# A megakernel of attention and a recurrent layer: transposes of normalized tiles moved from TensorE and VectorE to DMA

**Profiler page.** The page is one execution under the profiler, slowest core; times in us unless marked ns, Lnnn a source line. Parts: engine busy times, 40 slices in busy tenths (PEclk is TensorE's granted clock), DMA queues, the critical chain, the costliest instruction groups (busy, mean ns, idle before and its releaser), DMA issues.

```text
span 1344.0 us, 25955 instructions; the slowest of 8 cores (1332.8 to 1344.0 us)
## 1 busy us (share of the span) xinstructions
PE 1296.0 (96%) x8256; PEld 734.8 (55%) x8256; DVE 838.6 (62%) x1460; ACT 571.4 (43%) x1572; POOL 398.7 (30%) x874
## 2 busy tenths in 40 slices
PE   4999999999999999998999999999999999999995
PEld 2587777777777777453444444444444444444442
DVE  6358778999999976672645545445454452226887
ACT  1246666666666665562222222122222221212665
POOL 3025444555555533331100101001010110001876
PEclk9999999999999998999999999999999999999998
DMA  9989999766667768739322222222222213019878
GB/s 201 194 148 152 169 162 174 188 166 166 165 167 181 173 187 266 231 111 253 125 94 80 94 93 80 95 78 85 91 88 69 66 56 68 0 32 344 266 248 253
DMA packets 129445, 196.76 MB, mean 146 GB/s; under 512 B 72576, under 2 KB 82816, under 8 KB 126848
## 3 DMA queue, kind: packets, MB, share of 16 engines
q1 hardware_dynamic: 112976, 168.37, 41.3%
q0 software_dynamic: 16336, 26.74, 15.0%
HBM read 153.14 MB, written 79.69 MB: 173 GB/s over the span
## 4 chain that ended last, share of the span: by engine, by line
PE 90%; DMA 5%; DVE 2%; issue 1%; POOL 1%; SPq 0%; ACT 0%; DVEq 0%; another core or an unknown queue 0%; POOLq 0%; ACTq 0%
PE ps_big L322 16%; PE ps_s L437 10%; PE ps_big L449 10%; PE ps_s L449 10%; PE ps_big L437 10%; PE ps_big L310 8%; PE ps_big L350 7%; PE ps_big L333 3%; PE ps_s L508 3%; PE ps_big L508 2%; PE ps_o L508 2%; PE ps_o L386 2%; PE ps_s L369 2%; PE ps_t L399 1%; PE ps_t L415 1%; DMA xrb<-xr 1%
## 5 line engine op out<-in xcount | busy, mean ns | idle before, releaser
L995 POOL TENSOR_SCALAR pn<-p,rl 128x128 bf16<-128x128 f32 x512 | 181.7, 373 | 301.1 <-DVE rl L605 301.1
L880 ACT ACTIVATE p<-ps_s,nm 128x128 f32<-128x128 f32 x512 | 181.4, 366 | 119.0 <-DVE nm L609 113.2
L695 DVE SCALAR_TENSOR_TENSOR ti<-ti,tg 128x512 f32<-128x512 f32 x64 | 44.2, 690 | 139.5 <-ACT tg L931 139.5
L322 PE MATMUL ps_big<-xT,wq 128*128 128x256 bf16 x1024 | 123.6, 275 | 1.0 <-DMA wq<-wqT 1.0
L310 PE MATMUL ps_big<-wv,xT 128*128 128x512 bf16 x512 | 122.9, 388 | 0.2 <-DVE xT L568 0.2
L350 PE MATMUL ps_big<-wo,zT 128*128 128x512 bf16 x512 | 120.7, 379 | 0.8 <-ACT zT L891 0.8
L322 PE MATMUL ps_big<-xT,wk 128*128 128x256 bf16 x1024 | 121.2, 273 | 0.0
L322 PEld LDWEIGHTS ps_big<-xT,wq 128*128 128x128 bf16 x1024 | 98.7, 99 | 12.3 <-issue 1.2
L609 DVE TENSOR_REDUCE nm<-ps_s 128x4 f32<-128x512 f32 x128 | 88.4, 691 | 27.0 <-PE ps_s L369 24.2
L880 ACT ACTIVATION_READ_ACCUMULATOR p<-ps_s,nm 128x1 f32 x512 | 104.1, 203 | 0.0
L322 PEld LDWEIGHTS ps_big<-xT,wk 128*128 128x128 bf16 x1024 | 97.7, 98 | 10.7
(11 more groups left out here) (163 smaller groups left out, 2485.5 us busy)
## 6 DMA issues: line engine op xcount, KB each, us to landing
z_scr<-zb SPq DMA_DIRECT2D x32, 512.0 KB, 9.5
h<-x_scr SPq DMA_DIRECT2D x29, 512.0 KB, 6.9
out<-h SPq DMA_DIRECT2D x28, 512.0 KB, 4.0
xin<-x SPq DMA_DIRECT2D x26, 512.0 KB, 7.0
zb<-z_scr SPq DMA_DIRECT2D x24, 512.0 KB, 4.3
xrb<-xr SPq DMA_DIRECT2D x24, 512.0 KB, 3.5
x_scr<-xrb SPq DMA_DIRECT2D x24, 512.0 KB, 2.9
vst<-v_scr SPq DMA_DIRECT2D x64, 128.0 KB, 6.9
```

The source lines that it names most:

```text
L322: mm = t.matmul(bank[:, e * 256:(e + 1) * 256], w[:, ft * D + c * 128:ft * D + (c + 1) * 128], xT[n % 2][:, ft * 512 + half * 256:ft * 512 ...
L880: ex = a.activation(p32[G % 2][:, c], psS[G % 2][:, c], AF.Exp, bias=nm[G % 2][:, pk:pk + 1], accum_out=ls[G % 2][:, pk:pk + 1])
L995: op = g.tensor_scalar(pn[G % 2][:, c], p32[G % 2][:, c], rl[G % 2][:, pk:pk + 1], 1.0, AL.mult, AL.mult)
```

**Timings so far.**

| | value |
|---|---|
| time, median of 3 runs | 1354.76 us (1354.26 to 1356.59) |
| profiled execution, slowest core | span 1344.0 us, cores 1332.8 to 1344.0 us |
| busy: TensorE, its weight loads, VectorE | 96%, 55%, 62% |
| busy: ScalarE, GpSimd | 43%, 30% |
| chain that ended last, by engine | PE 90%, DMA 5%, DVE 2% |
| attention, 60 to 480 us: TensorE busy, VectorE busy, DMA share | 418.64 us, 352.47 us, 0.80 |
| 480 to 560 us: TensorE busy, DMA share | 75.78 of 80 us, 0.84 |
| recurrence, 660 to 1130 us: TensorE busy, DMA share | 470.00 of 470 us, 0.26 |
| TensorE transposes (L399, L415) | 512 matmuls of 128x128 |
| VectorE copies out of PSUM (L568, L680) | 64, of 652 and 687 ns at the median |

**Computes.**

```python
def attn(x, Wq, Wk, Wv, Wo, bo):              # x is (8, 4096, 1024); H = 16 heads, hd = 64
    q, k, v = ((x @ W.T).reshape(N, S, H, hd).transpose(0, 2, 1, 3) for W in (Wq, Wk, Wv))
    att = einsum('nqhd,nkhd->nhqk', q, k)     # after the transpose: 16 x 16 for each position
    att = softmax(att / sqrt(hd), axis=3)
    out = einsum('nhqk,nkhd->nqhd', att, v).reshape(N, S, D)
    return out @ Wo.T + bo
def ffn(x, wf, uf, bf, ..., in_c):            # a scan over axis 0: 8 steps
    def step(c, xt):
        ft = sigmoid(xt @ wf.T + c @ uf.T + bf)
        it = sigmoid(xt @ wi.T + c @ ui.T + bi)
        gt = tanh(xt @ wc.T + c @ uc.T + bc)
        return ft * c + it * gt, None
    c_final, _ = lax.scan(step, c0, x)
    return tanh(x @ wo.T + c_final @ uo.T + bo)

x = x + layernorm(attn(layernorm(x)))
x = x + layernorm(ffn(layernorm(x)))
```

**Modification.** Each tile but the first eight of the attention's input is now transposed by a transposing DMA on SyncE's queue, which reads the normalized tile and writes `xT` directly. For the later tiles it reads SBUF; tiles 0 to 7 of the second half are read from their DRAM scratch, so that the buffers `xl` and their loads are gone. TensorE's transposes and VectorE's copies of these tiles are gone, and the readers of `xT` wait for the DMA instead.

```diff
@@ -77,6 +77,9 @@
 for _k in BIG:
     ACT_CNT.append((ACT_CNT[-1] if ACT_CNT else 0) + (_k[0] in "VKQF"))
     DVE_CNT.append((DVE_CNT[-1] if DVE_CNT else 0) + (_k[0] in "KQZM"))
+
+
+XT_LAST = [max(BN[k] for k in BIG if k[0] in "VKQ" and k[1] == n) + 1 for n in range(NB)]
 
 
...
@@ -302,8 +303,10 @@
                 if BIG[b - 3][0] in "KQZM":
                     t.wait_ge(e_dve, DVE_CNT[b - 3])
             if kind == "V":
-                if half == 0:
+                if half == 0 and n < 2:
                     t.wait_ge(s_t1e, n * 4 + i + 1)
+                elif half == 0:
+                    t.wait_ge(d_t1[i % 2], 16 * (2 * n + i // 2 - 3))
                 if n == 0 and i == 0:
                     t.wait_ge(d_w[f"V{half}"], 16)
                 for ft in range(8):
@@ -312,8 +315,11 @@
                                   start=ft == 0, stop=ft == 7)
             elif kind in "KQ":
                 w = wk if kind == "K" else wq
-                if i == 0:
+                if i == 0 and n < 2:
                     t.wait_ge(s_t1e, n * 4 + 2 * half + 2)
+                elif i == 0:
+                    t.wait_ge(d_t1[0], 16 * (2 * n + half - 3))
+                    t.wait_ge(d_t1[1], 16 * (2 * n + half - 3))
                 if n == 0 and half == 0 and i % 2 == 0:
                     t.wait_ge(d_w[f"{kind}{i // 2}"], 16)
                 for e in range(2):
@@ -325,7 +331,7 @@
                                       start=ft == 0, stop=ft == 7)
             elif kind == "F":
                 if i == 0:
-                    t.wait_ge(p_t2e, 4)
+                    t.wait_ge(d_xl[0], 64)
                     t.wait_ge(d_fw[0] if half == 0 else d_fa[2 * half], 16)
                 elif i == 4 and half > 0:
                     t.wait_ge(d_fw[2 * half], 16)
@@ -400,22 +406,6 @@
                                  xln[u % 2][:, ft * 128:(ft + 1) * 128], ident[:])
             mm.then_inc(s_t1, 1)
 
-        def flip2(u):
-            if u < 8:
-                t.wait_ge(d_xl[u // 4], 64)
-                src = xl[u]
-            else:
-                t.wait_ge(p_ap, u + 1)
-                src = xln2[u % 2]
-            if u == 0:
-                t.wait_ge(s_t1e, 32)
-            else:
-                t.wait_ge(p_t2e, u)
-            for ft in range(8):
-                mm = t.transpose(psT[:, ft * 128:(ft + 1) * 128],
-                                 src[:, ft * 128:(ft + 1) * 128], ident[:])
-            mm.then_inc(p_t2, 1)
-
         for u in range(4):
             flip1(u)
         for i, key in enumerate(head_groups()):
@@ -431,8 +421,11 @@
                 t.wait_ge(e_dve, DVE_CNT[len(BIG) - 5 + q])
             else:
                 t.wait_ge(g_ev, q - 3)
-            if k == 0:
-                t.wait_ge(p_t2e, 4 * n + 4)
+            if k == 0 and n == 1:
+                t.wait_ge(d_xl[1], 64)
+            elif k == 0:
+                t.wait_ge(d_t2[0], 16 * (2 * n - 2))
+                t.wait_ge(d_t2[1], 16 * (2 * n - 2))
             for ft in range(8):
                 t.matmul(fbank[q % 4][:],
                          fwt[2 * gi][:, ft * D + mt * 128:ft * D + (mt + 1) * 128],
@@ -461,12 +454,6 @@
                 group(key)
             if G >= 3:
                 values(G - 3)
-            if n < 6 and s % 4 == 3:
-                flip1((n + 2) * 4 + s // 4)
-            if n == 6 and s in (2, 5, 8, 11):
-                flip2((2, 5, 8, 11).index(s))
-            if n == 7 and s in (0, 2, 4, 6):
-                flip2(4 + s // 2)
         group(("Z", 7, 2, 0))
         group(("Z", 7, 2, 1))
         values(NG - 3)
@@ -486,8 +473,6 @@
             for k in range(3, 24):
                 w_part(n, k)
                 u_part(n, k)
-                if n < NB - 1 and k in (7, 12, 17, 22):
-                    flip2((n + 1) * 4 + (k - 7) // 5)
 
         def h_free(hq):
             if hq < 4:
@@ -555,7 +540,9 @@
         def apply1(u):
             r = u % 2
             v.wait_ge(s_rs, u + 1)
-            if u >= 2:
+            if u >= 10:
+                v.wait_ge(d_t1[r], 16 * (u // 2 - 4))
+            elif u >= 2:
                 v.wait_ge(s_t1, u - 1)
             xi = xhead[u] if u < 8 else xin[r]
             v.tensor_scalar(xln[r][:], xi[:], mv[r][:, 0:1], rs_[r][:],
@@ -663,21 +650,13 @@
             if 1 <= u < 8:
                 v.wait_ge(d_exl, 16 * u)
             elif u >= 10:
-                v.wait_ge(p_t2, u - 1)
+                v.wait_ge(d_t2[r], 16 * (u // 2 - 4))
             elif u >= 8:
                 v.wait_ge(s_big, len(BIG))
             x1 = exr if u < 8 else xrb[r]
             dst = exl if u < 8 else xln2[r]
             v.tensor_scalar(dst[:], x1[:], mv2[r][:, 0:1], rs2[r][:],
                             AL.subtract, AL.mult).then_inc(p_ap, 1)
-
-        def flip2_out(u):
-            n, tt = u // 4, u % 4
-            v.wait_ge(p_t2, u + 1)
-            if tt == 0 and n >= 2:
-                v.wait_ge(d_xs[n % 2], 16 * (n // 2))
-            dst = xT[n % 2][:].rearrange("p (f t) -> p f t", f=8)[:, :, tt * 128:(tt + 1) * 128]
-            v.tensor_copy(dst, psT[:].rearrange("p (f t) -> p f t", f=8)).then_inc(p_t2e, 1)
 
         def cell(n, mt):
             i = n * 8 + mt
...
@@ -850,8 +819,11 @@
             if kind == "F":
                 if i == 0:
                     a.wait_ge(e_dve, DVE_CNT[BN[("M", 0, half, 0)]])
-                    a.wait_ge(p_t2, 4)
-                elif i >= 2:
+                    a.wait_ge(s_ap, 32)
+                elif i == 1:
+                    a.wait_ge(d_t1[0], 16 * 12)
+                    a.wait_ge(d_t1[1], 16 * 12)
+                if i >= 2:
                     a.wait_ge(s_S, i - 1)
                 a.activation(gat[i % 2][half][:], bank[:], AF.Tanh, bias=b0[half][:, i:i + 1],
                              scale=0.5 if half < 2 else 1.0).then_inc(e_act, 1)
@@ -1166,9 +1138,32 @@
             s.wait_ge(p_ap, u + 1)
             s.dma_start(out=xl_scr[u], in_=exl[:]).then_inc(d_exl, 16)
 
-        def xl_load(u):
-            s.wait_ge(d_exl, 16 * (4 if u < 4 else 8))
-            s.dma_start(out=xl[u][:], in_=xl_scr[u]).then_inc(d_xl[u // 4], 16)
+        def xt_tile(n, tt):
+            return xT[n % 2][:].rearrange("p (f t) -> p f t", f=8)[:, :, tt * 128:(tt + 1) * 128]
+
+        def flip1(u):
+            n, tt = u // 4, u % 4
+            s.wait_ge(s_ap, u + 1)
+            if tt == 0:
+                s.wait_ge(s_big, XT_LAST[n - 2])
+            s.dma_start_transpose(out=xt_tile(n, tt), in_=xln[u % 2][:]).then_inc(d_t1[u % 2], 16)
+
+        def flip_xl(u):
+            if u % 4 == 0:
+                s.wait_ge(d_exl, 16 * (u + 4))
+                s.wait_ge(s_big, XT_LAST[6 + u // 4])
+            s.dma_start_transpose(out=xt_tile(u // 4, u % 4), in_=xl_scr[u]).then_inc(d_xl[u // 4], 16)
+
+        def flip2(u):
+            n, tt = u // 4, u % 4
+            s.wait_ge(p_ap, u + 1)
+            if tt == 0:
+                if n == 2:
+                    s.wait_ge(s_big, len(BIG))
+                else:
+                    s.wait_ge(s_f, 24 * (n - 2))
+                s.wait_ge(d_xs[n % 2], 16 * (n // 2))
+            s.dma_start_transpose(out=xt_tile(n, tt), in_=xln2[u % 2][:]).then_inc(d_t2[u % 2], 16)
 
         def u_stage(i):
             s.wait_ge(d_pre[2 * i + 1], 64)
@@ -1193,7 +1188,11 @@
             s.dma_start(out=x1_scr[u], in_=xrb[u % 2][:]).then_inc(d_x1[u % 2], 16)
 
         def xs_store(n):
-            s.wait_ge(p_t2e, 4 * n + 4)
+            if n < 2:
+                s.wait_ge(d_xl[n], 64)
+            else:
+                s.wait_ge(d_t2[0], 16 * (2 * n - 2))
+                s.wait_ge(d_t2[1], 16 * (2 * n - 2))
             s.dma_start(out=xs_scr[n], in_=xT[n % 2][:]).then_inc(d_xs[n % 2], 16)
 
         s.dma_start(out=ident[:], in_=id_d).then_inc(d_id, 16)
@@ -1237,25 +1236,20 @@
             for key in slot_groups(G):
                 if key[0] == "Z" and key[3] == 1:
                     zstore(key[1] * 4 + key[2])
-            if n < 6 and sl % 4 == 2 and G // 4 + 10 < 32:
-                xload(G // 4 + 10)
+            if n < 6 and sl % 4 == 2:
+                if G // 4 + 10 < 32:
+                    xload(G // 4 + 10)
+                flip1(G // 4 + 8)
             if n == 6:
                 if sl == 0:
-                    s.wait_ge(s_ap, 32)
                     for u in range(4):
-                        xl_load(u)
+                        flip_xl(u)
                 elif sl == 4:
                     s.wait_ge(s_big, BN[("V", 7, 3, 1)] + 1)
                     u_stage(1)
                 elif sl == 7:
                     s.wait_ge(s_big, BN[("M", 0, 1, 0)] + 1)
                     u_stage(0)
-                    s.wait_ge(p_ap, 8)
-                    s.wait_ge(d_ex1, 16 * 8)
-                    s.wait_ge(d_vs[0], 16 * 12)
-                    s.wait_ge(d_vs[1], 16 * 12)
-                    for u in range(4, 8):
-                        xl_load(u)
```

(19 more changed lines are left out.)

**Effect.** The edit cost 0.81% of the run time.

The kernel with the change took 1364.96 us at the median of 5 runs (1360.36 to 1368.26), the kernel before 1354.26 us (1350.84 to 1356.59): a ratio of 1.0081, with a 95% interval of 1.0058 to 1.0105. It is slower by 0.8%, where a gain of 18 us was forecast. The profiled execution took 1360.42 us; its slowest core is core 4. Some later runs, in which the cores of one half of the chip showed a lower clock, took 70 to 200 us longer; the ratios leave them out, the medians given for the experiments don't.

What follows compares the result with a forecast made beforehand. The prediction took TensorE to bound the kernel (busy 96% of the span): 29 us off for removed transposes and a wait, 8 us added for the late wc load, 3 us for contention, so -18 us, 1337 us, range 1323 to 1368.

Steps and rivals of the forecast that it cites:

- the 25 us of 56 tiles: Gain on TensorE from removing the transposes of 56 tiles, each holding it for 0.45 us: 25 us.
- the attention's slack: Time in the attention between a tile's transposing DMA and its first reader, put at some four slots, so no wait priced.
- the attention leaves some four slots: Claim that tiles in the attention have some four slots for the DMA to land, more than the recurrence's 10.4 us.
- the 10.4 us found in the recurrence: Recurrence, last tile of a batch: from about 687.5 us to the batch's start at 697.9 us, enough for 6 to 7 us.
- the term of 3 us for contention: Loss of some 3 us added to the forecast for contention, with no place in the kernel named.
- 8 us forecast, at 2 us a transpose: Loss at the wc load, where TensorE already waits 2.2 us: four transposes ahead of it in SyncE's queue cost 8 us.
- TensorE's wait of 4.1 us for VectorE: Wait in a tile's transpose for VectorE's apply, forecast to go: a gain of 4.1 us.
- The way to slower that was named: Transposing DMAs of 12 us or more hold up SyncE's queue; batch starts wait, wc some 30 us late: about 1375 us; slower 0.26.

**Why the prediction was wrong.**

The main cause: in the attention 24 tiles are now brought to the V matmuls (the value projections, the first to read a tile) by DMAs that take up to 20.8 us to land between 95 and 260 us, while on the slowest core the V matmuls come 6.1 us (first tile) and 9.9 us (a later one) after the issue. TensorE, which from 90 to 490 us had no wait of a microsecond on any core, waits 10.9 to 23.7 us per core for these tiles, and behind waits of 5.9 and 11 us its matmuls run at half pace. The attention's stage grew by 10.0 us where it should have shrunk by 12.6 us. With these 24 transposes put back on TensorE the kernel took 1.1 points less (ratio to the time before 0.9968, against 1.0081), and with GpSimd's copies that stage the recurrence's weights in DRAM spread over the attention, transposes untouched, 0.8 points less, and the V waits fell from 17.9 to 2.8 us at the median of the cores.

Point by point:

- That TensorE bounds the kernel and that a tile's transposes are worth 0.45 us was right. On the six cores with every matmul in the trace TensorE's busy time fell by 17.6 us at the median; that counts the stretches at half pace, which, by an estimate from the distances between the starts of matmuls, hold 7.5 us more than before. Together that is the 25 us of 56 tiles. And with the staging spread out six of eight cores showed the attention 7.5 to 15.3 us shorter, where 28 tiles (24 and the four of the second half in it) are 12.6 us.
- The step that failed is the attention's slack: a transposing DMA was put at 6 to 7 us to landing, and "the attention leaves some four slots", more than the 10.4 us found in the recurrence, so that no wait was priced there. Both halves were wrong. The slack was taken from the order of the program, four slots of some 3.9 us, and not from the timeline, where VectorE finishes the tile only at the end of its slot, the transpose is issued right behind (101.5 and 102.12 us), and the V matmuls come 6.1 and 9.9 us after the issue. And the landing was taken from medians of the whole kernel, 5.6 and 6.9 us, where the stretch counts: the transposes' own median is 5.9 us on core 4, which would have been enough, but two of its first five took over 15 us. A wait is made by the tail. A warning was on the page before: its DMA share is 0.8 or more in each of the first seven slices, up to 235 us. So the term of 3 us for contention had 22.6 us to cover in this stage alone (10.0 and 12.6).
- The load of the weights wc, behind four of the transposes in SyncE's queue, was the right place and nearly the right size: 8 us forecast, at 2 us a transpose; the four held the queue for 10.86 us on core 4, and TensorE's wait is 7.9 us at the median after, 1.4 us before. What was missed is the half pace behind the wait; with the load put ahead of the four transposes the stage fell by 9.5 us.
- That TensorE's wait of 4.1 us for VectorE, ahead of a tile's transpose early in the recurrence, would go was right, and yet 4.0 to 4.8 us stand there: TensorE waits once, at the start of the last batch. Core 4, GpSimd's queue, SyncE's and TensorE:

```profile
1117.89 0.85 POOL L1022 DMA_DIRECT2D uo<-uo2T  x1
1119.30 1.56 SPq L1166 DMA_TRANSPOSE xT<-xln  x1
1120.75 0.75 POOL L1027 DMA_DIRECT2D uo<-uo2T  x1 [2.01 <-DMA x_scr<-xrb]
...
1133.80 3.57 PE L430 MATMUL ps_s<-xT,wf 128*128 128x512 bf16 x8 [4.69 <-DMA xT<-xln]
```

The last tile's transpose is issued between two loads of 1 MB from GpSimd and lands after 14.4 us; the other 23 of the recurrence on this core land in 3.0 to 4.0 us, and on each of the eight cores it is the last one that takes long, 13.6 to 14.5 us. Nothing stands ahead of it in its own queue but a store that lands by 1120.2 us. By the trace this is the same cause as in the attention, in its plainest form: of the DMA engines' time from 1119 to 1134 us GpSimd's queue takes 83.3%, SyncE's 11.8%. It was read from the trace and not tried by a run. The recurrence gained 8.4 us, where 14.9 us were forecast; the wait of 4.0 to 4.8 us and the half pace behind it (on core 4 two groups of eight matmuls took 3.57 and 2.61 us, where 1.89 us are usual) come to about the difference.

- The way to slower that was named had the right mechanism, DMAs of 12 us or more, but put it at the six batch starts of the recurrence, where only one of them was hit, and priced it at 1375 us. That the range, 1323 to 1368 us, holds the measured time is therefore owed to its width and not to the mechanism.

The sum by stages: +2.6, +10.0, +7.1, -8.4 and -0.2 us make +11.1 us, and the time rose by 10.7 us. The 2.6 us of the head are a longer wait for the wq load on four cores, ahead of the first transposing DMA; in the four variants timed besides the same stage is 0.8 to 3.2 us over before, and no run settles whether that belongs to the change. How much of the attention's loss is the transposing itself is open as well: with plain copies in place of the 24 transposes, which leave the tiles as they are, the kernel took 0.6 points less than the change, and its V waits were 10.1 us at the median, not 17.9 us.

The Trainium skill, page "DMA: Bandwidth & Descriptors", section "Issuing engines are not separate DMA queues", says that the DMAs of all issuing engines run on the same 16 DMA engines and interleave. The trace agrees, with the transpose that took 14.4 us beside GpSimd's two loads and 3.1 us at the median.

**What to carry to other kernels.**

Before work is moved from a busy engine to a DMA, take the slack from the timeline, from the issue to the first reader, at the tightest use, and hold it against the slowest landings of that very stretch, not against a median of the kernel. A DMA on the critical path shares its engines with every other queue, so look at what else is issued within its landing time; here it was the staging of weights, first read back at about 505 us, whose traffic, beside the transposes, made TensorE wait from 95 to 260 us, and to spread it out brought the kernel back to the time before the change. A wait of some microseconds on TensorE cost more than its length here, 13.6 us for 11.04 us in one case, since the matmuls behind it ran at half pace.

**What the runs showed of the hardware.**

- A transposing DMA of a tile of 128x1024 in bf16 (256 KB) takes 1.23 us to issue on SyncE's queue and 3.1 us to land where little else moves (recurrence, median of core 4); a plain copy with the same access takes 0.60 us to issue and lands in 3.0 us at the least. The Trainium skill, page "Advanced Engine Details and Errata", section "X-Bar Transpose (TRN2)", calls transposing DMAs as fast as regular ones; the shortest landings agree (3.1 and 3.0 us), the issue does not.
- From DRAM, behind other transfers, four transposes held SyncE's queue for 10.86 us.
- After TensorE had been idle for 11.04 and 4.69 us, its granted clock was 0.51 (119 to 125 us) and 0.50 (1133 to 1138 us): matmuls of 128x512 took up to 634 ns where 379 ns are usual, the pace of the lower of the two levels, 1.2 GHz and not 2.4, and eight of them in a row took 3.57 us behind the wait of 4.69 us where 1.89 us are usual.
